# One 256-column product for centring and mapping in a thirty-pass recurrence

**Profile.** How to read it: one execution, slowest core, us unless ns; L and a number is a source line. 1 busy time by engine, 2 the same in 40 slices (tenths; PEclk the granted TensorE clock), 3 DMA queues, 4 the chain that set the end, 5 groups by cost and what they waited for, 6 DMA issues and landing times.

```text
span 513.5 us, 10006 instructions
## 1 busy us (share of the span) xinstructions
PE 454.7 (89%) x3064; PEld 287.0 (56%) x3064; DVE 332.7 (65%) x886; ACT 335.4 (65%) x883; POOL 154.2 (30%) x160
## 2 busy tenths in 40 slices
PE   2689988888898889887899999999999988789996
PEld 1533325453352442532788888888888854455323
DVE  2266734372462652734789989998998957956664
ACT  1024763557548656566899999999999966116662
POOL 4700300200000000000477777777777732002000
PEclk9999999998999999989999999999999999989999
DMA  6358200000000000000000000000000000000641
GB/s 258 107 190 271 61 2 0 1 0 19 16 12 6 16 18 16 0 0 0 1 0 0 0 0 0 0 0 0 0 0 0 0 1 2 3 1 0 142 110 41
DMA packets 13393, 16.59 MB, mean 32 GB/s; under 512 B 3168, under 2 KB 12192, under 8 KB 13120
## 3 DMA queue, kind: packets, MB, share of 16 engines
q1 hardware_dynamic: 12720, 15.00, 10.0%
q10 hardware_dynamic: 144, 1.22, 0.6%
q0 software_dynamic: 512, 0.13, 0.2%
HBM read 15.70 MB, written 0.66 MB: 32 GB/s over the span
## 4 chain that ended last, share of the span: by engine, by line
issue 46%; POOL 22%; PE 22%; DVE 4%; ACT 3%; DMA 2%; POOLq 1%; ACTq 0%
PE ps L565 22%; POOL f_rstd_sb L547 18%; POOL ids L529 3%; DMA ids<-id_table,idx 1%; DVE act_h L1227 1%; ACT squares L1035 1%; POOL wide L539 1%; DMA idx<-token_idx 1%; ACT logs L1040 1%; DVE space L1233 1%; DVE space L1227 1%; POOLq L546 1%; POOLq L544 0%; DVE space L1230 0%; DVE norm_tmp L1233 0%
## 5 line engine op out<-in xcount | busy, mean ns | idle before, releaser
L547 POOL TENSOR_TENSOR f_rstd_sb<-f_sumsq,minus_half 128x4 f32<-128x4 f32 x120 | 120.8, 1007 | 201.7 <-DVE f_sumsq L1481 201.7
L565 PE MATMUL ps<-ct,space 128*128 128x128 f32 x496 | 91.6, 308 | 4.2 <-ACT space L1143 1.6
L1233 DVE SCALAR_TENSOR_TENSOR space<-ps,f_c_gain,space 128x128 f32<-128x128 f32 x240 | 73.2, 347 | 18.0 <-ACT space L1133 10.9
L565 PEld LDWEIGHTS ps<-ct,space 128*128 128x128 f32 x496 | 68.6, 188 | 17.2 <-ACT space L1143 10.3
L565 PE MATMUL ps<-f_w,space 128*128 128x128 f32 x480 | 73.2, 275 | 0.0
L1143 ACT ACTIVATE space<-space 128x128 f32<-128x128 f32 x240 | 68.2, 310 | 2.7 <-DVE space L1233 0.4
L565 PEld LDWEIGHTS ps<-f_w,space 128*128 128x128 f32 x480 | 63.0, 192 | 0.0
L1138 ACT ACTIVATE f_squares<-ps 128x128 f32<-128x128 f32 x240 | 61.6, 278 | 0.3 <-PE ps L565 0.3
L1133 ACT ACTIVATE space<-ps,f_c 128x256 f32<-128x256 f32 x120 | 55.5, 462 | 3.8 <-PE ps L565 1.2
L799 PE MATMUL ps<-ct,space 128*128 128x128 f32 x240 | 52.0, 298 | 1.2 <-DVE space L1227 1.2
L1227 DVE TENSOR_TENSOR space<-ps,f_rstd_sb 128x256 f32<-128x256 f32 x120 | 49.8, 415 | 0.8 <-POOL f_rstd_sb L547 0.8
(11 more groups left out here) (241 smaller groups left out, 665.0 us busy)
## 6 DMA issues: line engine op xcount, KB each, us to landing
space<-id_dram SPq DMA_DIRECT2D x5, 768.0 KB, 6.0
wide<-share_dram SPq DMA_DIRECT2D x12, 256.0 KB, 6.7
wide<-id_dram SPq DMA_DIRECT2D x3, 768.0 KB, 10.9
ct<-consts ACTq DMA_DIRECT2D x1, 1192.0 KB, 5.7
wt<-weights SPq DMA_DIRECT2D x1, 1150.0 KB, 8.4
la<-layer_a SPq DMA_DIRECT2D x4, 225.5 KB, 2.5
lb<-layer_b SPq DMA_DIRECT2D x4, 194.5 KB, 2.4
space<-id_dram SPq DMA_DIRECT2D x3, 256.0 KB, 4.3
```

The source lines that it names most:

```text
L547: nc.gpsimd.tensor_tensor(f_rstd_sb[:, g, :], f_sumsq[:, g, :], minus_half[:, :], ALU.pow).then_inc(f_rstd, 1)
L565: return nc.tensor.matmul(o, l, r, start=start, stop=stop, **kw)
L1233: return V.scalar_tensor_tensor(out=o, in0=a, scalar=s, in1=b, op0=op0, op1=op1)
```

**Old kernel.**

| what | value |
|---|---|
| median of 3 executions | 514.59 us (514.35 to 517.07) |
| the profiled execution | 515.66 us, span 513.5 us |
| TensorE busy, products | 454.7 us (89%) |
| TensorE busy, weight loads | 287.0 us (56%) |
| ScalarE busy | 335.4 us (65%) |
| VectorE busy | 332.7 us (65%) |
| GpSimd busy | 154.2 us (30%) |
| granted TensorE clock, mean | 0.99 |

**Task.**

```python
def step(h, _):
    h = h + 0.01 * jnp.tanh(h)
    h = h * jax.nn.sigmoid(h)
    h = _layernorm(h, ln_w, ln_b)            # over the 64 features
    h = jnp.einsum('bsc,dc->bsd', h, W) + b
    return (h, None)
x, _ = jax.lax.scan(step, x, None, length=30)
```

**Patch.** The centring matrix and the layer's matrix stand side by side in one tile of 128 x 256, so that one product of 256 columns gives both for a half group. The results of a group share one bank of PSUM. In each slot TensorE now does the first half's product, the transposes of group t-2, and the second half's product; one semaphore reports both products. ScalarE does one Square of 256 columns per group, and waits for that semaphore. On all four engines two passes are written out and the other 28 run in a loop of four passes. The arithmetic is the same.

```diff
--- before.py
+++ after.py
@@ -28,6 +28,8 @@
 LAYERS = 4
 FF = 256
 ITERS = 30
+AHEAD = 2
+BODY = 4
 E = 8
 HID = 128
 LEAVES = 8
@@ -208,7 +210,7 @@
         f_mid = view(2)
         f_gate = view(4)
         f_wt = sb("f_wt", [P, P])
-        f_w = sb("f_w", [P, P])
+        f_cw = sb("f_cw", [P, 2 * P])
         f_sumsq = sb("f_sumsq", [P, NG, 4])
         f_rstd_sb = sb("f_rstd_sb", [P, NG, 4])
         minus_half = sb("minus_half", [P, 4])
@@ -331,7 +333,6 @@
         f_gate_ready = sem("f_gate_ready")
         f_squared = sem("f_squared")
         f_rstd = sem("f_rstd")
-        f_centred = sem("f_centred")
         f_mapped = sem("f_mapped")
         f_summed = sem("f_summed")
         f_scaled = sem("f_scaled")
@@ -459,12 +460,17 @@
 
             return ps[:, 4 + g % 2, (g // 2) * GC:(g // 2 + 1) * GC]
 
-        def centred(k):
-
-            return ps[:, k, 0:P]
+        def products(g):
+
+            return ps[:, (2, 3, 6, 7)[g], :].rearrange("p (k m w) -> p k m w", k=2, m=2)
+
+        def centred(g):
+
+            return products(g)[:, :, 0, :].rearrange("p k (h d) -> p k h d", h=HALVES)
 
         def mapped(g):
-            return ps[:, (2, 3, 6, 7)[g], 0:GC]
+
+            return products(g)[:, :, 1, :].rearrange("p k (h d) -> p k h d", h=HALVES)
 
         def half_group(t, g, k):
             return t[:, (2 * g + k) * P:(2 * g + k + 1) * P]
@@ -541,10 +547,15 @@
             nc.gpsimd.memset(f_squares[:, :, D:D + 1], EPS * D).then_inc(pool_order, 1)
             pool.wait_ge(pool_order, 2)
 
-            with pool.Fori(0, ITERS) as i:
-                for g in range(NG):
-                    pool.wait_ge(f_summed, i * NG + (g + 1))
-                    nc.gpsimd.tensor_tensor(f_rstd_sb[:, g, :], f_sumsq[:, g, :], minus_half[:, :], ALU.pow).then_inc(f_rstd, 1)
+            def power(s, g):
+                pool.wait_ge(f_summed, s + 1)
+                nc.gpsimd.tensor_tensor(f_rstd_sb[:, g, :], f_sumsq[:, g, :], minus_half[:, :], ALU.pow).then_inc(f_rstd, 1)
+
+            for s in range(AHEAD * NG):
+                power(s, s % NG)
+            with pool.Fori(0, (ITERS - AHEAD) // BODY) as i:
+                for r in range(BODY * NG):
+                    power(i * (BODY * NG) + (AHEAD * NG + r), r % NG)
 
             nc.gpsimd.memset(euler[:, :], math.e).then_inc(euler_set, 1)
             for b in range(4):
@@ -785,12 +796,13 @@
                 last = mm(state_ps(g), C("ident"), group(f_state, g))
             last.then_inc(f_turned, NG)
 
+            def product(s, t, k):
+                pe.wait_ge(f_gate_ready, s * 2 + k + 1)
+                return mm(products(t)[:, k, :, :].rearrange("p m w -> p (m w)"), half_group(f_gate, t, k), f_cw[:, :])
+
             def slot(s, t, ending=False):
                 if not ending:
-
-                    for k in range(2):
-                        pe.wait_ge(f_gate_ready, s * 2 + k + 1)
-                        mm(centred(k), half_group(f_gate, t, k), C("center")).then_inc(f_centred, 1)
+                    product(s, t, 0)
                 if runs(s, 2, ending, t):
 
                     g = (t - 2) % NG
@@ -799,15 +811,13 @@
                         last = nc.tensor.transpose(state_ps(g)[:, k * P:(k + 1) * P], half_group(f_tok, g, k), C("ident"))
                     last.then_inc(f_turned, 1)
                 if not ending:
-                    for k in range(2):
-                        last = mm(mapped(t)[:, k * P:(k + 1) * P], half_group(f_gate, t, k), f_w[:, :])
-                    last.then_inc(f_mapped, 1)
-
-            for t in range(NG):
-                slot(t, t)
-            with pe.Fori(1, ITERS) as i:
-                for t in range(NG):
-                    slot(i * NG + t, t)
+                    product(s, t, 1).then_inc(f_mapped, 1)
+
+            for s in range(AHEAD * NG):
+                slot(s, s % NG)
+            with pe.Fori(0, (ITERS - AHEAD) // BODY) as i:
+                for r in range(BODY * NG):
+                    slot(i * (BODY * NG) + (AHEAD * NG + r), r % NG)
             for t in range(2):
                 slot(ITERS * NG + t, t, True)
@@ -1133,20 +1143,19 @@
                     A_(group(f_tanh, t), state_ps(t), ACT.Tanh, bias=f_c[:, 0:1], scale=1.0 / NORM_GAIN).then_inc(f_tanh_ready, 1)
                 if runs(s, 1, ending, t):
                     g = (t - 1) % NG
-                    for k in range(2):
-                        act.wait_ge(f_centred, s * 2 + k - 1)
-                        A_(f_squares[:, 4 * g + 2 * k:4 * g + 2 * k + 2, 0:D], centred(k).rearrange("p (h d) -> p h d", h=HALVES),
-                           ACT.Square).then_inc(f_squared, 1)
+                    act.wait_ge(f_mapped, s)
+                    A_(f_squares[:, 4 * g:4 * g + 4, 0:D].rearrange("p (k h) d -> p k h d", k=2), centred(g),
+                       ACT.Square).then_inc(f_squared, 1)
                 if not ending:
                     for k in range(2):
                         act.wait_ge(f_mid_ready, s * 2 + k + 1)
                         A_(half_group(f_gate, t, k), half_group(f_mid, t, k), ACT.Silu, scale=1.0 / NORM_GAIN).then_inc(f_gate_ready, 1)
 
-            for t in range(NG):
-                slot(t, t)
-            with act.Fori(1, ITERS) as i:
-                for t in range(NG):
-                    slot(i * NG + t, t)
+            for s in range(AHEAD * NG):
+                slot(s, s % NG)
+            with act.Fori(0, (ITERS - AHEAD) // BODY) as i:
+                for r in range(BODY * NG):
+                    slot(i * (BODY * NG) + (AHEAD * NG + r), r % NG)
             slot(ITERS * NG, 0, True)
 
             nc.scalar.preload_act_table_set(log_exp)
@@ -1346,7 +1355,8 @@
 
             dve.wait_ge(pe_prep, 6)
             dve.wait_ge(late_weights_in, 16)
-            order.did(TS(f_w[:, :], bank(4)[:, 0:P], NORM_GAIN * D ** 0.5, None, ALU.mult, ALU.bypass))
+            order.did(V.tensor_copy(f_cw[:, 0:P], C("center")))
+            order.did(TS(f_cw[:, P:2 * P], bank(4)[:, 0:P], NORM_GAIN * D ** 0.5, None, ALU.mult, ALU.bypass))
             order.did(TT(f_c[:, :], bank(4)[:, P:P + 1], W("ffn_b"), ALU.add))
             order.wait()
             TS(f_c_gain[:, :], f_c[:, :], NORM_GAIN, None, ALU.mult, ALU.bypass).then_inc(vec_prep, 1)
@@ -1477,21 +1487,21 @@
                             ALU.add, ALU.add).then_inc(f_mid_ready, 1)
                 if runs(s, 1, ending, t):
                     g = (t - 1) % NG
-                    dve.wait_ge(f_squared, s * 2)
+                    dve.wait_ge(f_squared, s)
                     V.tensor_reduce(f_sumsq[:, g, :], f_squares[:, 4 * g:4 * g + 4, :], AX.X, ALU.add).then_inc(f_summed, 1)
                 if runs(s, 2, ending, t):
                     g = (t - 2) % NG
                     dve.wait_ge(f_rstd, s - 1)
                     dve.wait_ge(f_mapped, s - 1)
                     TT(group(f_tok, g).rearrange("p (j h d) -> p j h d", j=2, h=HALVES),
-                       mapped(g).rearrange("p (j h d) -> p j h d", j=2, h=HALVES),
+                       mapped(g),
                        f_rstd_sb[:, g, :].rearrange("p (j h) -> p j h", j=2).unsqueeze(3).broadcast_to([P, 2, HALVES, D]), ALU.mult).then_inc(f_scaled, 1)
 
-            for t in range(NG):
-                slot(t, t)
-            with dve.Fori(1, ITERS) as i:
-                for t in range(NG):
-                    slot(i * NG + t, t)
+            for s in range(AHEAD * NG):
+                slot(s, s % NG)
+            with dve.Fori(0, (ITERS - AHEAD) // BODY) as i:
+                for r in range(BODY * NG):
+                    slot(i * (BODY * NG) + (AHEAD * NG + r), r % NG)
             for t in range(2):
                 slot(ITERS * NG + t, t, True)
             dve.wait_ge(f_turned, ITERS * NG + NG)
```

**Predicted.** The prediction took a loop of waits through Square, VectorE, turn and second product, 2.01 us a slot, as the bound. (2.01 - 1.40) x 120 = 73 us on top of 514.6 gave 588 us, range 567 to 608.

**Effect.** The edit cost 17.1% of the run time.

| | before | after |
|---|---|---|
| profiled execution | 515.66 us | 602.31 us |
| span | 513.5 us | 600.5 us |
| ratio after / before | | 1.171 (95% interval 1.166 to 1.177) |
| first to last power on GpSimd (119 slots) | 166.5 us | 253.8 us |
| mean slot in it | 1.40 us | 2.13 us |

A forecast was written before the change was run, and what follows sets the result against it.

The forecast's parts named there:

- the engines have less to do and the kernel is slower all the same: Recurrence: ScalarE and TensorE get lighter, yet waits lengthen each slot from 1.40 to 2.01 us; chance of slower 0.92.
- the merged product closes the ring: Each slot: Square now waits for the second half product, behind the turn of group t-2; loop at least 2.01 us.
- the ring runs through VectorE's order: On VectorE, scaling stands behind the next group's reduction, which waits for the previous Square; 0.33 us to scaling, scaling 0.41.
- the power on GpSimd and the Silu stay hidden: Each slot: the power, 1.01 us, belongs to the slot before and Silu runs beside VectorE's part; neither lengthens the loop.
- the four-pass loop saves little: Pass ends in the recurrence: fewer loop ends save at most 0.2 us in each pass, already contained in the 1.40.
- The size: Recurrence: 120 slots at 2.01 instead of 1.40 us add 73 us, giving 588 us for the kernel.
- the second product with its hop to Square: TensorE to ScalarE, end of each slot's loop: 256-column product 0.40 us, then hop 0.06 us.
- The Square: ScalarE, start of each slot's loop: one Square of 256 columns 0.41 us, then hop 0.06 us to the reduction.
- The way to a faster kernel that was named: Recurrence: loop of waits does not bind, ScalarE stays the limit; slot 1.25 us, kernel about 497 us; chance of faster 0.06.

**Why the prediction was right, and which term was too small.**

The kernel went from about 515 to about 602 us because the change made ScalarE's Square wait for a product that stands behind the turn, and so closed a ring of waits through ScalarE, VectorE and TensorE that takes 2.13 us and has to be run once per slot; before, a slot took 1.40 us. 120 x (2.13 - 1.40) = 88 us, and the profiled executions differ by 86.7 us.

- The forecast that the engines have less to do and the kernel is slower all the same held. It shows in busy time by stretch (us, then PE, PEld, DVE, ACT, POOL with their counts, and the granted clock), before and after:

```profile
265.00:400.00 135.00, 132.83 (x965) 120.51 (x964) 122.46 (x386) 130.78 (x482) 96.88 (x97) 1.00 0.00 0
```

```profile
250.00:500.00 250.00, 171.37 (x702) 89.97 (x702) 159.67 (x469) 133.88 (x469) 118.02 (x118) 1.00 0.00 0
```

ScalarE's busy time fell from 1.36 to 1.14 us a slot (97% of the stretch before, 54% after), and TensorE's weight loads from 1.25 to 0.77 us a slot. The products of TensorE, which have 512 columns a slot before and after, show 1.38 and 1.46 us a slot. The Trainium skill, Trainium Kernel Development and Optimization, Performance Expectations, says that matmul busy time is a bad metric for how close a kernel is to roofline, because matmuls are pipelined, and names MFU (the share of the peak arithmetic rate) and the weight loads' busy share as the good ones. The trace agrees: the same columns show more busy time after the change. That TensorE has room was measured: two added idle products in every slot left the kernel at 603.87 us (1.172 of the kernel before, against 1.171).
- The forecast that the merged product closes the ring was shown, not only argued: with centring and mapping as separate products again, Square waiting for centring alone, and one Square per slot and the loop of four passes kept, the kernel took 513.39 us (0.9998 of before). With only the turn moved behind both products it took 564.3 us: then Square, Silu and both products alone make a ring of 1.80 us. The two parts work together: moving the turn gives back about 36 us, and the other 51 go once Square need not wait for the mapping, with the turn still in the middle. Whether a Square per half, each waiting for its own merged product, would have been enough was not tried.
- The forecast that the ring runs through VectorE's order (the reduction of one group ahead of the scaling of the group before) was shown at the full clock: with the two swapped the kernel took 587.99 us instead of 603.87, both with idle products added.
- The forecast that the power on GpSimd and the Silu stay hidden held for the change as made, for Silu only just: the ring through it takes 2.02 us.
- The forecast that the four-pass loop saves little held: alone it took the kernel before from 513.26 to 510.62 us. In the changed kernel the slots across a loop's end start 2.13 to 2.14 us apart like all others, so its ends are lost in the waits.
- The size was 14 us short (588 forecast). The step that was mis-sized is the second product with its hop to Square: 0.40 + 0.06 us were summed, 0.64 was measured. This float32 product stands in the trace as two records of 0.38 us, the second started 0.22 us after the first, 0.60 us together; the forecast took the size of one record for the whole product. The hint stood in the page before: 480 records for 240 mapping products. The Square was sized the other way, 0.41 + 0.06 against 0.42 measured to the reduction, which hides part of the miss. Net 0.13 us in each of 120 slots is 16 us.
- The way to a faster kernel that was named (ScalarE stays the limit, 497 us) did not occur, and its premise does not hold in the trace: ScalarE was not the limit before. Inside a pass its row has no gaps, but the records overlap and hide waits. One slot of the kernel before, from Tanh to Tanh:

```profile
330.96 0.46 ACT L1133 ACTIVATE space<-ps,f_c 128x256 f32<-128x256 f32 x1
...
331.46 0.61 DVE L1233 SCALAR_TENSOR_TENSOR space<-ps,f_c_gain,space 128x128 f32<-128x128 f32 x2
...
331.84 0.57 ACT L1143 ACTIVATE space<-space 128x128 f32<-128x128 f32 x2
...
332.31 0.46 ACT L1133 ACTIVATE space<-ps,f_c 128x256 f32<-128x256 f32 x1
```

By the trace each Silu starts 0.03 us after the half of VectorE's addition that it needs, and the pair takes 0.57 us, against 0.50 in the changed kernel. So Tanh, addition, Silu and the next Tanh already made a ring of waits, of 1.35 us, the slot inside a pass; this is read from the trace, and no run tried it. With the products apart and one Square per slot, ScalarE's work was down to 112.58 us in 135, and the slot was still 1.385 us: Square, Silu and the two centring products make a ring of that length.

**What to carry to other kernels.**

In a software pipeline of engines with in-order queues, follow every new wait round until it comes back to its own instruction, add up the steps from start to start along that ring from the timeline, and divide by the number of slots that it spans (one, in all the rings here): the longest such ring, and not the busiest engine, set the slot in this case. When a ring is cut, look for the next longest. Merging two products into one saves weight loads, but whoever needs only the first result now waits for both, and for whatever stands between. When a duration per instruction is taken from a table, compare the count with the program's: one product may be several records.

**What the runs showed of the hardware.**

- Each float32 product of the recurrence stands as two matmul records: 480 for 240 products of 256 columns, 960 for 480 of 128 columns. The float32 transposes stand as one each (240 for 240). The time until the result of a product can be used is that of the pair (0.60 us at 256 columns), not the mean of one record (0.406).
- A row almost without gaps can hide waits: before, ScalarE was busy 130.78 of 135 us, and its two Silus, which followed VectorE's addition, took 0.57 us; in the changed kernel, where that addition had long ended, they took 0.50.
- TensorE's granted clock fell at the entry to the recurrence in one program and not in another after nearly the same work. With the scaling first and no idle products, it was 1.00 from 200 to 246 us, with 37.51 us of products, then 0.50 (1.2 GHz) to the recurrence's end: 3.17 us a slot and 728.6 us. In the profiled execution of the changed kernel it was 0.96 from 200 to 246 us, with 37.39 us of products, and 1.00 in the recurrence. With two idle products per slot the swapped order ran at 1.00 and took 588.0 us. What decides between the two levels at the entry was not tried.
- Two idle products in every slot, where TensorE waits anyway, cost nothing measurable: 1.172 of the kernel before with them, 1.171 without.
